# One score matmul in place of two in the first block of a streamed cross attention

**Profile.** The page is one execution under the profiler, slowest core; times in us unless marked ns, Lnnn a source line. Parts: engine busy times, 40 slices in busy tenths (PEclk is TensorE's granted clock), DMA queues, the critical chain, the costliest instruction groups (busy, mean ns, idle before and its releaser), DMA issues.

```text
span 968.3 us, 33889 instructions
## 1 busy us (share of the span) xinstructions
PE 928.8 (96%) x14373; PEld 665.2 (69%) x14375; DVE 757.6 (78%) x2022; ACT 581.6 (60%) x1556; POOL 214.0 (22%) x157
## 2 busy tenths in 40 slices
PE   4999999999999999999999999999999999688998
PEld 3777776777777777777777777777776665344886
DVE  6577677778777877787778777877789999856995
ACT  4365556665666566656665666666666665534874
POOL 3112212221122112311231123112211110101797
PEclk9999999999999999999999999999999999599999
DMA  9211111021112111211121112111111101593691
GB/s 222 95 46 46 30 52 46 19 62 45 46 43 38 46 45 46 35 46 46 45 35 45 46 48 33 46 46 54 27 46 46 19 8 28 195 329 128 202 356 40
DMA packets 85671, 69.57 MB, mean 72 GB/s; under 512 B 55424, under 2 KB 75792, under 8 KB 82064
## 3 DMA queue, kind: packets, MB, share of 16 engines
q1 hardware_dynamic: 85136, 67.41, 23.6%
q10 hardware_dynamic: 384, 0.00, 0.0%
HBM read 67.14 MB, written 0.26 MB: 70 GB/s over the span
## 4 chain that ended last, share of the span: by engine, by line
PE 76%; DVE 12%; POOL 5%; issue 3%; ACT 1%; DMA 1%; SPq 1%; POOLq 0%; DVEq 0%; ACTq 0%
PE bank_k L460 15%; PE bank_v L455 15%; PE bank_k L455 11%; PE bank_v L460 9%; PE bank_o L513 9%; PE bank_s L487 8%; POOL expert_lo L946 4%; DVE probT L1000 4%; DVE prob L989 3%; PE bank_s L700 2%; PE bank_t L487 1%; DMA wq_nat<-in_wq 1%; PE bank_t L479 1%; ACT prob L773 1%; PE bank_s L479 1%
## 5 line engine op out<-in xcount | busy, mean ns | idle before, releaser
L773 ACT ACTIVATE prob<-prob,neg_max 128x384 f32<-128x384 f32 (+2 forms) x576 | 330.1, 576 | 260.0 <-DVE neg_max L1016 260.0
L989 DVE CUSTOM_DVE_ANT_0 prob<-bank_s,mask_sb,neg_max 128x384 f32<-128x384 f32 (+2 forms) x288 | 155.9, 579 | 148.8 <-PE bank_t L487 113.9
L905 POOL TENSOR_TENSOR c_lo<-raw,c_hi 128x512 fp32r<-128x512 f32 (+1 forms) x96 | 123.1, 1287 | 539.7 <-ACT c_hi L739 539.7
L1000 DVE STREAM_TRANSPOSE probT<-prob 128x1536 f32<-128x1536 f32 (+2 forms) x144 | 234.5, 1628 | 4.1 <-ACT prob L773 1.9
L989 DVE CUSTOM_DVE_ANT_0 prob<-bank_t,mask_sb,neg_max 128x384 f32<-128x384 f32 (+2 forms) x288 | 155.1, 576 | 0.0
L513 PEld LDWEIGHTS bank_o<-probT,v_ring 128*32 128x32 f32 x6272 | 94.9, 112 | 47.8 <-issue 35.6
L487 PE MATMUL bank_s<-k_ring,q_sb 32*32 32x384 f32 (+1 forms) x2048 | 112.7, 483 | 6.0 <-DVE nm_raw L989 5.9
L487 PE MATMUL bank_t<-k_ring,q_sb 32*32 32x384 f32 (+1 forms) x2048 | 116.0, 485 | 0.0
L513 PE MATMUL bank_o<-probT,v_ring 128*32 128x64 f32 x6272 | 106.6, 224 | 6.6 <-DVE probT L1000 6.6
L773 ACT ACTIVATION_READ_ACCUMULATOR prob<-prob,neg_max 128x1 f32 x576 | 109.0, 189 | 0.0
L455 PE MATMUL bank_v<-c_hi,wk_hi 128*128 128x512 f32 (+1 forms) x228 | 92.7, 407 | 0.4 <-DVE wk_lo L1082 0.4
(11 more groups left out here) (234 smaller groups left out, 1454.9 us busy)
## 6 DMA issues: line engine op xcount, KB each, us to landing
raw<-in_ctx_rest SPq DMA_DIRECT2D x24, 1024.0 KB, 4.9
expert<-in_wg SPq DMA_DIRECT2D x16, 512.0 KB, 5.4
expert<-in_wu SPq DMA_DIRECT2D x16, 512.0 KB, 6.4
expert<-in_wd SPq DMA_DIRECT2D x16, 512.0 KB, 7.3
mask_sb<-in_mask SPq DMA_DIRECT2D x112, 48.0 KB, 2.2
wk_nat<-in_wkT SPq DMA_DIRECT2D x4, 256.0 KB, 5.9
wv_nat<-in_wvT SPq DMA_DIRECT2D x1, 1024.0 KB, 8.4
wq_nat<-in_wq SPq DMA_DIRECT2D x4, 256.0 KB, 9.6
```

Of the source, the lines that this page charges most:

```text
L773: nc.scalar.activation(held, held, ACT.Exp, bias=neg_max[s % 2][:, n:n + 1], scale=-1.0, accum_out=row_sum[s % 2][:, n:n + 1]).then_inc(pr ...
L905: nc.gpsimd.tensor_tensor(c_lo[c % 2][:, cc, 0:w], raw[c % 2][:, cc, 0:w], c_hi[c % 2][:, cc, 0:w].bitcast(F32), ALU.subtract)\
L989: nc.vector.tensor_tensor_reduce(out=prob[u % PROB_SLOTS][:, r, 0:w], in0=ps_head[r][:, 0:w], in1=mask_sb[:, t, 0:w], scale=-1.0, scalar=n ...
L1000: nc.vector.transpose(probT[p % 2][:, :, 0:tiles_of(s), Q * (u % 2):Q * (u % 2 + 1)], prob[u % PROB_SLOTS][:, :, 0:cols_of(s)] .rearrange( ...
```

**Timings so far.**

- median of 3 runs: 970.44 us
- the profiled execution, its own time: 970.76 us
- its span in the profile: 968.3 us
- TensorE busy (matmul): 928.8 us (96%), 14373 instructions
- VectorE busy: 757.6 us (78%)
- ScalarE busy: 581.6 us (60%)
- GpSimd busy: 214.0 us (22%)
- TensorE on the chain that ended last: 76%
- mean granted TensorE clock: 0.987 of full

**Reference program.**

```python
q = _w8a8_linear(x, wq, bq).reshape(B, N, H, D).transpose(0, 2, 1, 3)
k = (cond @ wk.T + bk).reshape(B, L, H, D).transpose(0, 2, 1, 3)      # L = 12544, H = 16, D = 32
v = (cond @ wv.T + bv).reshape(B, L, H, D).transpose(0, 2, 1, 3)
scores = jnp.einsum('bhnd,bhld->bhnl', q, k) * inv_sqrt_d + mask[:, None]
attn = jax.nn.softmax(scores, axis=-1)
o = jnp.einsum('bhnl,bhld->bhnd', attn, v)
```

**Modification.** The keys of chunk 0 go to the upper 256 columns of their ring piece in place of the lower 256. Chunk 1's keys are in the next piece, so the 768 keys of the first block are now contiguous, and one matmul with 6 x 32 columns takes the place of one with 2 x 32 and one with 4 x 32.

```diff
                     for i in range(NI):
                         to = ps_head[r][Q * i:Q * (i + 1), :]
+                        first, step = RING[(s, g)]
+                        n = len(chunks)
                         if s == 0:
-                            for c, off in ((0, 0), (1, width_of(0))):
-                                n = width_of(c) // Q
-                                keys = k_ring[rows, piece_of(c, g), 0:P * n].rearrange("p (j k) -> p j k", j=n)
-                                mm = nc.tensor.matmul(to[:, off:off + Q * n].rearrange("p (j a) -> p j a", j=n),
-                                                      q_sb[rows, g, Q * t:Q * (t + 1)], keys[:, :, Q * i:Q * (i + 1)],
-                                                      start=True, stop=True, tile_position=(D * r, Q * i))
+                            keys = k_ring[rows, first:first + n, :].rearrange("p n k -> p (n k)")[:, KB - KB0:n * KB]\
+                                .rearrange("p (j k) -> p j k", k=P)
+                            mm = nc.tensor.matmul(to[:, 0:cols_of(0)].rearrange("p (j a) -> p j a", a=Q),
+                                                  q_sb[rows, g, Q * t:Q * (t + 1)], keys[:, :, Q * i:Q * (i + 1)],
+                                                  start=True, stop=True, tile_position=(D * r, Q * i))
                         else:
-                            first, step = RING[(s, g)]
-                            n = len(chunks)
...
-                    nc.scalar.activation(k_ring[:, piece_of(c, k), 0:w], ps_group[n % 2][:, 0:w], ACT.Identity,
+                    nc.scalar.activation(k_ring[:, piece_of(c, k), KB - w:KB], ps_group[n % 2][:, 0:w], ACT.Identity,
                                          bias=bk_c[:, k:k + 1]).then_inc(kept, 1)
```

**Predicted.** The prediction took TensorE to bound the kernel where the change acts, its first block paying by instruction. Its terms were 970.4 - 10.1 + 1 = 961.3 us, with a range of 959.3 to 964.8 us.

**Effect.** New time over old: 0.9948, so faster.

| | before | after |
|---|---|---|
| median | 970.48 us (7 runs, 969.51 to 972.92) | 966.59 us (7 runs, 963.49 to 967.39) |
| ratio, 95% interval | | 0.9948 (0.9932 to 0.9964) |
| the profiled execution, its own time | 970.76 us | 967.39 us |
| its span in the profile | 968.3 us | 964.5 us |
| TensorE busy, instructions | 928.8 us, 14373 | 922.7 us, 13863 |

The medians differ by 3.9 us; the ratio, which rests on all the runs, makes it 5.0 us (3.5 to 6.6 us). 9.1 us had been forecast. The execution in the profile is the longest of the seven; the two shortest, 963.49 and 963.86 us, had a mean granted clock of 0.985, where it had 0.982.

What follows compares the result with a forecast made beforehand.

Steps and rivals of the forecast that it cites:

- TensorE bounded the first block: First block, 36 to 120 us: TensorE busy practically throughout, VectorE at most 17.6 us of each 21 us stretch.
- the two matmuls for each head and quarter cost more than their columns: First block's scores: a unit pays by instruction, 1.22 us, while later units with more columns take 0.85 and 0.64 us.
- a line through the units of 256 and 384 columns: Later blocks' units, 0.64 and 0.85 us, give 0.53 us for a first-block unit of 192 columns.
- half of the old time: First-block unit, if issue sets the pace: half of 1.22 us, 0.61 us.
- the 10.1 us forecast: First block's 16 units: each saves 0.63 us on its scores, 10.1 us in all.
- The way to the other side: First block: reading across two ring pieces slows matmuls some 0.1 us each; 6 us more, 976 us; slower: chance 0.02.
- about 1 us back: First block, 57 to 78 us: scores waiting for VectorE's reads, with its extra work there, return about 1 us.
- a gain of the first block travels to the last block: Later blocks run at TensorE's pace or on chains starting from it, so the gain should reach the end.

**Why the prediction was wrong: the gain of the units was there, and waits for VectorE, with the clock that fell behind one of them, took more than half of it back.**

The change makes one score matmul for each head and quarter of the keys in the first block where there were two, over the same columns. The block has 16 units, each the scores of four heads for 32 queries. The forecast was 961.3 us, within 959.3 to 964.8 us, from 970.4 us; the medians were 970.48 us before and 966.59 us after, 3.9 us less in place of 9.1 us (by the ratio of all the runs 5.0 us, 3.5 to 6.6 us).

Right was that TensorE bounded the first block and that the two matmuls for each head and quarter cost more than their columns. A unit took 1.22 us before and takes 0.54 us now where nothing holds it up. The forecast said 0.59 us, between a line through the units of 256 and 384 columns (0.53 us) and half of the old time (0.61 us). The line was the better of the two: half the matmuls took less than half the time, and with one matmul for each head and quarter the three sizes go by columns. So 16 units shed 16 x 0.68 = 10.9 us, a little more than the 10.1 us forecast. With the keys in their new place but the two matmuls back, the kernel took 972.01 us beside 971.29 us of the kernel before (ratio 1.0007, 0.9998 to 1.0017), and its first block lasted 84.19 us, which puts the gain on the matmuls. The way to the other side, matmuls that are slow across two ring pieces, did not come about.

The step that failed is the term "about 1 us back", what the waits for VectorE would cost: in the first block they cost 4.2 us, and the lower clock behind one of them 1.6 us more. The forecast saw that VectorE has 17.6 us of work in the stretch from 57 to 78 us and that TensorE would want it in 18.5 us, and took the sum of the work for the limit. But VectorE's work there isn't spread evenly: the quantising of the output weight comes in three lumps, each in program order ahead of the mask of the next unit, and TensorE's scores may not run ahead by more than one unit. The first, the maximum, takes 2.6 us (2.24 + 0.17 + 0.18) and the third, rounding and conversion, 3.5 us (1.19 + 2.32); these two made TensorE wait. The second, 2.3 us between them, did not: VectorE was idle for 2.05 us behind it. With the long scores the first ended in time, and the third made TensorE stretch one unit by 0.33 us (0.88 + 0.67 for 1.22 us, at 83.03 us). That they were all but hidden then was measured: the kernel before with that weight work cut to a sixteenth took 971.16 us beside 971.29 us of the kernel before (ratio 0.9999, 0.9990 to 1.0009).

The first block went from 84.22 to 79.83 us. The losses, read from the trace of the changed kernel:

| what TensorE lost in the first block | us |
|---|---|
| first wait for VectorE (behind the maximum over the output weight): 1.01 idle, and scores of 1.55 for 0.54 | 2.0 |
| second wait (behind rounding and conversion of the weight): 1.55 idle, and scores of 1.54 for 0.54, less the 0.33 by which the same unit was stretched before | 2.2 |
| clock at 0.50 behind the first wait: 1.40 + 3.93 for 0.82 + 2.94 | 1.6 |
| a wait for the low part of the next context chunk, which GpSimd makes | 0.9 |
| sum | 6.7 |

10.9 - 6.7 = 4.2 us, where 4.39 us was measured. The main cause of the shortfall is thus VectorE's work on the output weight, 4.2 us of waits, with the lower clock behind the first of them, 5.8 us together. The test bears it out: the changed kernel's first block lost 5.77 us (79.83 to 74.06 us) when that work was cut to a sixteenth, and with the same cut in both kernels the change brings 9.5 us (971.16 to 961.63 us), where 9.1 us had been forecast. The clock's part was tested by itself: with four and six dummy matmuls in the two gaps of TensorE the clock stayed at 1.00 and the first block lasted 78.23 us in place of 79.83 us. That is the 1.6 us of the table, in one profiled execution of each; the whole time, 965.43 us (ratio 0.9941, 0.9925 to 0.9958, beside 0.9948 without the dummies), does not show it. The clock had no place in the forecast at all. The Trainium skill, "TensorE: Matmul & The Clock Gate", section "What's actually happening", says that "the default state is throttled, and activity releases the throttle"; the two levels in this trace, 0.50 and 1.00 (1.2 and 2.4 GHz), and the dummies' effect agree, though behind the second wait, 1.55 us without work, the clock stayed at 1.00.

The wait for GpSimd was not isolated. It stayed, and a second one of 0.3 us came, when VectorE's weight work was cut, so it does not come from that work. The likely reason, argued from the order of the work and not tested, is the shorter block: ScalarE splits the next chunk behind its exponentials, and GpSimd follows.

That a gain of the first block travels to the last block was right: GpSimd's last spreading of the factors starts 4.8 us earlier (836.80 for 841.63 us), as the first block's end does (117.68 for 122.47 us, of which 0.4 us was there at the block's start). Behind it 1.3 us are lost to TensorE's clock once more. The first 24 matmuls of the experts take (before, then after the change; start us, us, what):

```profile
892.21 7.27 PE bank_s L700 x24
887.35 8.61 PE bank_s L700 x24
```

The granted clock was 0.50 for 3.4 us there before the change (892.1 to 895.5 us) and for 6.8 us after it (886.6 to 893.5 us). In the other four kernels that were measured these matmuls took 7.35 to 7.40 us. So this loss belongs to the profiled execution of the changed kernel, as far as one of each can show it, and not plainly to the change; why the clock stayed low for longer is open. The profiled spans come out by it: 0.4 us at the block's start, 4.4 us in the block, less 1.3 us here, is 3.5 us, where 968.3 - 964.5 = 3.8 us was measured.

**What to carry to other kernels.**

Where an engine never waits, others may still be timed to the microsecond behind it. Before a stretch is shortened, lay the longest single pieces of the other in-order engines beside the time between two hand-overs as it will be, and not only the sums of the stretch: here a stretch in which VectorE had 17.6 us of work for 18.5 us seemed to cost about 1 us, and two lumps of weight work, one at each of its ends, cost 4.2 us of waits. And a new gap in a busy TensorE can cost more than its length, by the clock behind it: behind one of 1.01 us the clock cost 1.6 us more, behind one of 1.55 us nothing.

**What the runs showed of the hardware.**

The clock fell behind one wait and not behind another. Behind the gap of 1.01 us that ended at 59.04 us the granted clock was 0.50 from 60.6 to 64 us; behind the longer gap of 1.55 us that ended at 81.45 us it stayed at 1.00:

```profile
79.00:82.00 3.00, 1.45 (x20) 0.70 (x19) 3.00 (x8) 3.00 (x13) 0.98 (x1) 1.00 0.00 0
82.00:85.00 3.00, 3.00 (x80) 2.17 (x73) 2.82 (x14) 0.24 (x1) 1.29 (x1) 1.00 0.03 5
```

Why is open. It means that a gap's length alone doesn't price it. The clock may have its part in the spread of the changed kernel's runs (963.49 us at a mean clock of 0.985 to 967.39 us at 0.982), which wasn't tested.

VectorE's copies of 32 x 8 take 0.16 us, and at worst eight times that (durations min/median/max in ns):

```profile
L1010 DVE COPY nm_raw<-nm_raw x216: 158/159/1266, 43.9 to 833.5; 32x8 f32<-32x8 f32 x108
```

The long one ran from 74.30 us for 1.27 us, to 75.57 us, in the time of this piece of GpSimd's, which ended at 75.55 us:

```profile
74.26 1.29 POOL L905 TENSOR_TENSOR c_lo<-raw,c_hi 128x512 fp32r<-128x512 f32 x1 [20.56 <-ACT c_hi L739]
```

The Trainium skill, "SBUF — State Buffer", section "SBUF: two separate sides", tells of a pair of ports that VectorE and GpSimd share by an exclusive lock, held for the whole of an instruction; the trace agrees, with a copy that ends where GpSimd's instruction does. The hold delayed the second wait's weight work by 1.1 us. The kernel before had the like at the same place, three copies of 1.43 us for 0.55 us at 76.72 us, while GpSimd worked from 76.44 to 77.73 us; and in the changed kernel three copies ahead of the first wait's weight work took 0.94 us for 0.55 us, while GpSimd worked until 53.70 us. So part of both waits may be this hold; no run took it away.
